# The third feed-forward layer's gather, addition and norm, batch by batch inside the last attention

## What was changed

Layer 2's expert phase now ends when its rows are stored. The gathers are issued by GpSimd in the attention's block, batch by batch: those of batches 0 and 1 first, those of batch b + 2 from its loop's step b, ahead of the scatters of batch b - 2. VectorE adds and norms a batch two steps ahead (`combine`, `pre_scale`), ScalarE takes the root and copies the turned tiles, TensorE turns them in the bank of the query. The block for the norm is no longer called for this attention. The output's bias, added to all of `x` at once by GpSimd before, is added by VectorE for each batch after the scaling. `Count.link` adds an instruction and waits for it.

```diff
@@ layer3_attention, TensorE @@
+                    pe.wait_ge(pre_kept, b + 1)
+                    nc.tensor.matmul(q_bank[:, 0:TOK], w[:, 0, :], c.xnT[:, TOK * b:TOK * b + TOK], start=True, stop=True).then_inc(proj_q, 1)
+
+                def turn_x(b):
+                    pe.wait_ge(pre_scaled, TPB * (b + 1))
+                    need(pe, full_q, b)
+                    need(pe, routes.kept, b - 2)
+                    for t in range(TPB):
+                        last = nc.tensor.transpose(q_bank[:, P * t:P * t + P], c.xn[:, TPB * b + t, :], c.ident[:, :])
+                    last.then_inc(pre_turned, 1)
...
+                turn_x(0)
                 project(0)
                 find_logits(0)
                 for b in range(B):
                     turn(b)
                     if b < B - 1:
+                        turn_x(b + 1)
                         project(b + 1)
@@ ScalarE @@
+                def pre_root(b):
+                    at = routes.tiles(b)
+                    act.wait_ge(pre_var, b + 1)
+                    nc.scalar.activation(c.std[:, at], c.rstd[:, at], ACT.Sqrt).then_inc(pre_std, 1)
+
+                def pre_keep(b):
+                    act.wait_ge(pre_turned, b + 1)
+                    nc.scalar.copy(c.xnT[:, TOK * b:TOK * b + TOK], q_bank[:, 0:TOK]).then_inc(pre_kept, 1)
...
                     if b < B - 1:
+                        pre_keep(b + 1)
                         project(b + 1)
...
                     if b >= 1:
                         routes.act_exp(act, b - 1)
+                    if b + 2 < B:
+                        pre_root(b + 2)
@@ VectorE @@
+                def combine(b):
+                    for n in range(2 * TPB * b, 2 * TPB * (b + 1)):
+                        dve.wait_ge(c.back_in[n % 8], 16 * ((NT + n) // 8 + 1))
+                        xs = c.x[:, TPB + n // 2, :]
+                        if n % 2:
+                            dve.wait_ge(back_used, n)
+                        nc.vector.scalar_tensor_tensor(out=xs, in0=back[:, n % 8, :], scalar=c.gate2[:, n // 2, n % 2:n % 2 + 1], in1=xs,
+                                                       op0=ALU.mult, op1=ALU.add).then_inc(back_used, 1)
+                    dve.wait_ge(back_used, 2 * TPB * (b + 1))
+                    for t in range(TPB * b, TPB * b + TPB):
+                        pre.add(c.take_stats(TPB + t))
+                    pre.wait()
+                    for t in range(TPB * b, TPB * b + TPB):
+                        pre.add(nc.vector.bn_aggr(c.mean_var[:, t, :], c.stats[:, TPB + t, :]))
+                    pre.wait()
+                    at = routes.tiles(b)
+                    nc.vector.tensor_scalar(c.rstd[:, at], c.mean_var[:, at, 1], EPS, None, ALU.add).then_inc(pre_var, 1)
+
+                def pre_scale(b):
+                    at = routes.tiles(b)
+                    dve.wait_ge(pre_std, b + 1)
+                    pre.link(nc.vector.reciprocal(c.rstd[:, at], c.std[:, at]))
+                    for t in range(TPB * b, TPB * b + TPB):
+                        nc.vector.tensor_scalar(c.xn[:, t, :], c.x[:, TPB + t, :], c.mean_var[:, t, 0:1],
+                                                c.rstd[:, t:t + 1], ALU.subtract, ALU.mult).then_inc(pre_scaled, 1)
+
+                def pre_bias(b):
+                    dve.wait_ge(pre_scaled, TPB * (b + 1))
+                    xs = c.x[:, TPB * b + TPB:TPB * b + 2 * TPB, :]
+                    nc.vector.tensor_tensor(xs, xs, bias_vo[:, 1:2, :].to_broadcast([P, TPB, P]), ALU.add).then_inc(bias_added, 1)
...
+                combine(0)
+                pre_scale(0)
                 keep_v(0)
+                combine(1)
                 maxima(0)
-                routes.dve_constants(dve)
+                pre_scale(1)
                 for b in range(B):
...
                     if b >= 1:
                         routes.dve_scale(dve, b - 1)
+                    pre_bias(b)
...
                     if b >= 2:
                         routes.dve_place(dve, b - 2)
+                    if b + 2 < B:
+                        combine(b + 2)
                     add_to_x(b)
                     routes.dve_variance(dve, b)
+                    if b + 2 < B:
+                        pre_scale(b + 2)
@@ GpSimd @@
-                pool.wait_ge(loaded, 48)
-                xs = c.x[:, TPB:, :]
-                nc.gpsimd.tensor_tensor(xs, xs, bias_vo[:, 1:2, :].to_broadcast([P, NT, P]), ALU.add).then_inc(bias_added, 1)
-                for b in range(B):
-                    routes.pool_scatter(pool, b)
+                def gather(b):
+                    for n in range(2 * TPB * b, 2 * TPB * (b + 1)):
+                        need(pool, back_used, n - 7)
+                        pool.indirect_dma_start(out=back[:, n % 8, :], out_offset=None, in_=c.rows_out2[:, :],
+                                                in_offset=bass.IndirectOffsetOnAxis(ap=c.pos2[:, n:n + 1], axis=0)).then_inc(c.back_in[n % 8], 16)
+
+                gather(0)
+                gather(1)
+                for b in range(B + 2):
+                    if b + 2 < B:
+                        gather(b + 2)
+                    if b >= 2:
+                        routes.pool_scatter(pool, b - 2)
@@ experts_phase, SyncE of layer 2 @@
+                if layer == 2:
+                    for k in range(4):
+                        sp.wait_ge(stored[k], 16 * T // 4)
@@ experts_phase, GpSimd and VectorE @@
-                if layer != 1:
+                if layer == 3:
                     gather(pool)
...
-                if layer != 1:
+                if layer == 3:
                     combine(dve)
@@ build @@
-            if phase not in (layer0_attention, layer2_attention):
+            if phase not in (layer0_attention, layer2_attention, layer3):
                 norm_phase(c, c.norms)
```

More of the change, by code:

```diff
@@ L119, in __init__ @@
         self.a1_in, self.e1_in = self.sem("a1_in"), self.sem("e1_in")
+        self.pos2, self.gate2 = self.sb("pos2", [P, 2 * NT], I32), self.sb("gate2", [P, NT, 2], F32)
+        self.rows_out2 = None
         self.wiping = False
@@ L1707, in layer3_attention @@
         headT = sb("headT", [P, TOK], F32)
+        back = sb("back", [P, 8, P], F32)
+        back_used, pre_step, pre_var, pre_std = sem("back_used"), sem("pre_step"), sem("pre_var"), sem("pre_std")
+        pre_scaled, pre_turned, pre_kept = sem("pre_scaled"), sem("pre_turned"), sem("pre_kept")
         loaded, biased = sem("loaded"), sem("biased")
@@ L1724, in _ @@
                 sp.dma_start(bias_vo[:, :, :], arg["a3_bias_vo"]).then_inc(loaded, 16)
+                zero_used(c, sp)
                 for b in range(B):
@@ L1740, in project @@
                     nc.tensor.matmul(k_bank[:, :], w[:, 1, :], ctxT[:, p, :], start=True, stop=True).then_inc(proj_k, 1)
-                    need(pe, full_q, b)
-                    need(pe, routes.kept, b - 2)
-                    nc.tensor.matmul(q_bank[:, 0:TOK], w[:, 0, :], c.xnT[:, TOK * b:TOK * b + TOK], start=True, stop=True).then_inc(proj_q, 1)
                     need(pe, full_v, b)
@@ L1825, in _ @@
                 act.wait_ge(biased, 1)
+                pre_root(0)
+                pre_keep(0)
                 project(0)
+                pre_root(1)
                 exps(0)
@@ L1857, in maxima @@
                         nc.vector.tensor_reduce(neg_max[:, b % 2, t:t + 1], l_bank[t][:, :], AX.X, ALU.max, negate=True).then_inc(max_done, 1)
+                pre = Count(dve, pre_step)
+                def combine(b):
[26 more added lines that the diff above has]
+                    nc.vector.tensor_tensor(xs, xs, bias_vo[:, 1:2, :].to_broadcast([P, TPB, P]), ALU.add).then_inc(bias_added, 1)
                 def add_to_x(b):
@@ L1861, in add_to_x @@
                     dve.wait_ge(inv_done, b + 1)
-                    dve.wait_ge(bias_added, 1)
+                    dve.wait_ge(bias_added, b + 1)
                     for t in range(TPB):
@@ L1870, in _ @@
                 dve.wait_ge(loaded, 48)
+                routes.dve_constants(dve)
+                combine(0)
+                pre_scale(0)
                 keep_v(0)
+                combine(1)
                 maxima(0)
-                routes.dve_constants(dve)
+                pre_scale(1)
                 for b in range(B):
@@ L1902, in _ @@
             def _(pool):
-                pool.wait_ge(loaded, 48)
-                xs = c.x[:, TPB:, :]
-                nc.gpsimd.tensor_tensor(xs, xs, bias_vo[:, 1:2, :].to_broadcast([P, NT, P]), ALU.add).then_inc(bias_added, 1)
-                for b in range(B):
-                    routes.pool_scatter(pool, b)
+                def gather(b):
[10 more added lines that the diff above has]
+                        routes.pool_scatter(pool, b - 2)
+        release_used(c)
 def layer3(c, arg):
@@ L1957, in experts_phase @@
             at_f = sb("at_f", [P, NT, K], F32)
-            gate = sb("gate", [P, NT, K], F32)
```

(9 more changed lines are left out.)

## The program it belongs to

```python
def _layernorm(x, axis=-1, eps=1e-05):
    m = jnp.mean(x, axis=axis, keepdims=True)
    v = jnp.var(x, axis=axis, keepdims=True)
    return (x - m) / jnp.sqrt(v + eps)
...
    x = x + _L2_ffn_ref(_layernorm(x, axis=-1), L2_ffn_gate, ...)          # top 2 of 8 experts
    x = x + _L3_xattn_ref(_layernorm(x, axis=-1), ctx_1024, ctx_1024, ...) # one head of 128, biases
    x = x + _L3_ffn_ref(_layernorm(x, axis=-1), L3_ffn_expert_sel, ...)    # top 4 of 64 experts
    return x
```

## The kernel as it stood

| | before |
|---|---|
| median of 3 runs | 1382.36 us (1379.46 to 1395.54) |
| profiled execution | 1381.12 us, span 1379.1 us |
| TensorE / VectorE / ScalarE / GpSimd busy | 920.8 / 692.9 / 463.4 / 481.5 us |
| stretch 1020 to 1062 (gather, addition): VectorE / GpSimd busy | 14.37 / 30.24 us, TensorE 0 |
| stretch 1062 to 1072 (norm): TensorE / VectorE / ScalarE busy | 3.76 / 5.09 / 5.37 us |
| stretch 1072 to 1109.3 (attention, before the first scatter): VectorE / GpSimd busy | 21.98 / 4.51 us |
| stretch 1109.3 to 1162 (attention, scatters): VectorE / GpSimd busy | 48.98 / 40.41 us |
| stretch 1162 to 1193 (positions, scatters): VectorE / GpSimd busy | 25.48 / 23.89 us |

### One profiled run, no edit

One profiled execution on the slowest core, in us unless ns is written; L12 is line 12 of the kernel. 1 busy time (PEld: TensorE's weight loads), 2 busy tenths in 40 slices (PEclk: granted clock), 3 DMA queues, 4 the chain that ended last, 5 costly groups with the idle time before them and its releaser, 6 DMA issues. The chain is left out here.

```text
span 1379.1 us, 22295 instructions
## 1 busy us (share of the span) xinstructions
PE 920.8 (67%) x6791; PEld 590.5 (43%) x6791; DVE 692.9 (50%) x2362; ACT 463.4 (34%) x970; POOL 481.5 (35%) x755
## 2 busy tenths in 40 slices
PE   2799998868978279954788873089950785099200
PEld 1133333244656159832333322079950553098200
DVE  5678888363233324345556544034434498566222
ACT  2277877641221112212445441012211454044000
POOL 2433340016510130042545431600035167543475
PEclk7599999968975589985657665589975897599655
DMA  6254563379999728513443410178831111177212
GB/s 206 66 173 150 162 202 93 108 284 418 418 396 407 303 95 233 159 44 96 132 154 119 126 62 13 49 208 234 241 102 42 56 60 52 60 209 216 71 51 68
DMA packets 122953, 218.62 MB, mean 159 GB/s; under 512 B 14714, under 2 KB 87180, under 8 KB 112980
## 3 DMA queue, kind: packets, MB, share of 16 engines
q1 hardware_dynamic: 111556, 196.71, 42.4%
q0 software_dynamic: 9216, 18.89, 4.7%
q10 hardware_dynamic: 2064, 1.57, 0.4%
HBM read 100.33 MB, written 116.39 MB: 157 GB/s over the span
## 5 line engine op out<-in xcount | busy, mean ns | idle before, releaser
L666 DVE TENSOR_REDUCE a_neg_max<-bank 128x1 f32<-128x512 f32 x256 | 163.0, 683 | 46.7 <-PE bank L861 44.6
L726 ACT ACTIVATE wb<-bank 128x512 f32<-128x512 f32 x256 | 145.3, 600 | 47.9 <-PE bank L883 47.4
L2053 POOL DMA_INDIRECT e_back<-rows_out,e_pos x48 | 45.4, 946 | 227.1 <-DMA rows_out<-e_y 213.0
L661 DVE CUSTOM_DVE_ANT_0 bank<-bank,a_tri 128x128 f32<-128x128 f32 (+1 forms) x256 | 84.2, 387 | 62.1 <-PE bank L856 61.5
L861 PE MATMUL bank<-a_KS,a_QS 48*128 48x512 bf16 x256 | 98.8, 419 | 11.3 <-issue 10.5
L883 PE MATMUL bank<-a_QS,a_KS 51*128 51x256 bf16 x512 | 93.7, 280 | 15.3 <-DMA a_QS<-a_m_rows 7.8
L2297 PE MATMUL bank<-ident,e_xs 128*128 128x128 f32 x192 | 39.0, 287 | 96.1 <-DMA e_xs<-rows_in 61.6
L2044 POOL DMA_INDIRECT rows_in<-xn,e_pos x48 | 46.4, 967 | 134.9 <-SPq L1117 86.7
L2372 DVE TENSOR_TENSOR e_hT<-e_silu,bank 128x512 f32<-128x512 f32 x64 | 44.0, 687 | 97.6 <-ACT e_silu L2348 83.7
L2348 ACT ACTIVATE e_silu<-bank 128x512 f32<-128x512 f32 x64 | 38.2, 597 | 160.5 <-PE bank L2311 160.5
L901 PE MATMUL bank<-wb,a_V 128*9 128x256 f32 x1024 | 80.2, 387 | 7.5 <-ACT wb L726 5.8
(11 more groups left out here) (338 smaller groups left out, 2095.9 us busy)
## 6 DMA issues: line engine op xcount, KB each, us to landing
rows<-wb SPq DMA_DIRECT2D x17, 4096.0 KB, 29.9
e_up_w<-in_f_w SPq DMA_DIRECT2D x64, 512.0 KB, 3.9
rows_in<-wa SPq DMA_DIRECT2D x8, 1024.0 KB, 9.5
wa<-in_f_w SPq DMA_DIRECT2D x8, 1024.0 KB, 7.6
rows_out<-e_y SPq DMA_DIRECT2D x32, 256.0 KB
a_KS<-a_k_dram SPq DMA_DIRECT2D x32, 192.0 KB
wa<-in_f_w SPq DMA_DIRECT2D x8, 768.0 KB, 7.3
wb<-in_f_w SPq DMA_DIRECT2D x8, 768.0 KB, 25.5
```

The source lines that it names most:

```text
L661: nc.vector.tensor_tensor_reduce(out=a_bank[n % 3][:, near], in0=a_bank[n % 3][:, near], in1=tri[:, :, :].rearrange("q n k -> q (n k)")[:, ...
L666: nc.vector.tensor_reduce(least, a_bank[(2 * n + t) % 3][:, :], AX.X, ALU.max, negate=True).then_inc(max_done, 1)
L726: nc.scalar.activation(E[:, h % EBUFS, 512 * u:512 * u + 512], b_bank[u][:, :], ACT.Exp).then_inc(exp_done, 1)
L2053: pool.indirect_dma_start(out=back[:, n % BACK, :], out_offset=None, in_=rows_out[:, :], in_offset=bass.IndirectOffsetOnAxis(ap=pos[:, n:n ...
```

## Measured

The edit hardly moved the run time (-0.38%).

| | before | after |
|---|---|---|
| median of 20 runs each | 1379.51 us | 1374.11 us |
| after to before | | 0.9962 (95% interval 0.9944 to 0.9981) |
| profiled execution, span | 1381.12, 1379.1 us | 1377.46, 1375.8 us |
| first gather | 1020.24 us | 1019.60 us |
| first maximum, from the first gather on | +60.20 us | +17.07 us |

By the ratio the kernel is 0.38% faster, 5.2 us of 1379.51. In the profiles the seam from the first gather to the expert layer's first matmul is 3.98 us shorter (182.65 - 178.67), so the change acts where it was meant to, but little of the 43 us by which the first maximum comes earlier is left.

The account below looks back on a forecast made before the run. The prediction took VectorE to end the attention last, with GpSimd close behind. A first maximum 46 us earlier, less 33 us given back (26 + 6 + 1), left 13 us: 1369 us, range 1357 to 1379.

Parts of the forecast that it names:

- VectorE's added work: Attention loop on VectorE: additions, statistics, root, scaling and bias for six batches, plus leftovers, give back about 26 us.
- the waits for gathers: VectorE's additions wait for gathers of batches 4 to 7 queued behind GpSimd's scatters, some 6 us in all.
- the 1 us for the query: Attention, query path: the query's added turn and copy were put at a cost of 1 us.
- first maximum earlier: Start of attention: first maximum near 1034.4 instead of 1080.44, 46 us earlier, with gather and separate norm off the path.
- That VectorE, not GpSimd, ends the stage: End of attention: VectorE ends last; GpSimd by itself would end at about 1173 and gain 20 us.
- its 3.75 us: VectorE per batch: four additions with waits, two statistics, aggregate, root, scaling and a bias addition, estimated at 3.75 us.
- VectorE's added instructions as the whole price: Attention on VectorE: added instructions alone set the loss; forecast priced them at about 26 us, no chance as a rival.
- The two queues in lockstep: GpSimd and VectorE: last six batches' additions each wait about 6 us more, 36 us; kernel about 1392 us; no separate chance.
- The expert stage should only shift: Expert stage behind the attention: should only shift in time; no size given.

## Review

### Why the prediction was wrong

It forecast 13 us (1369 against 1382.36, range 1357 to 1379); the median of 1374.11 lies in the range, but the gain was 5.2 us. The direction was right, the size was not, and that the median lies in the range is in part luck: VectorE's added work and the waits for gathers were priced 10 us too high together, which made up for part of what was missed elsewhere.

**Main cause.** The diff puts the turn of the next batch's x at the head of TensorE's work for that batch, ahead of the key and value products, which don't need x. The turn waits for VectorE's scaling (28.1 us in six of the loop's seven rounds), so the products start only then, at half the clock, and VectorE waits for the values in every round: 12.34 us in the loop, against 1.92 before. With the turn moved behind the products and nothing else changed, those waits fell to 0.67 us, VectorE's last position work came 8.2 us earlier, the expert layer's first matmul 8.05 us earlier, and the kernel took 1367.78 us, a ratio to before of 0.9899 (0.9850 to 0.9948) instead of 0.9962 (0.9944 to 0.9981). The step of the forecast that failed is the 1 us for the query, "the query's added turn and copy cost 1 us", against 10.4 us more waiting for the values alone: it looked at the query alone and not at what stands behind the turn in the same queue.

**The clock is part of it, by an estimate most of it.** After the wait of 5.67 us that ended at 1099.17 us, the stretch with the products (1099.17 to 1103.07 us) had a granted clock of 0.50, the lower level of 1.2 GHz; the stretch of the wait still shows 0.89. All 16 key products then took 1055 to 1062 ns, against a median of 595 ns before. With the products ahead of the turn they followed straight on other matmuls, at 1.00 in one round, and had a median of 595 ns again. The Trainium skill, TensorE: Matmul & The Clock Gate, section "HAM oscillation — how this bites in real kernels", says of a kernel whose short stretches of matmuls alternate with waits for DMA that each such wait lets the clock fall, so that every stretch starts slow again; the trace agrees, with the 0.89 and 0.50 above, though the wait here is for VectorE. What the order costs without the clock wasn't measured apart: one edit moved both. An estimate from rows: at 1.00 the two products took 1.91 us in the kernel with the turn moved back, and the turn took 0.38 us in another round of it, 2.3 us together; here VectorE got the values 4.14 us after the wait's end (1099.17 to 1103.31), having 2.3 us of work of its own meanwhile. By this estimate the same order would have left it nearly no wait in this round at the full clock. The loop's first round points the same way: its turn (1040.70 us) waited for nothing, its two key products still took 1.92 us instead of 1.02, and VectorE waited 2.12 us.

**Term by term**, from the first gather:

| | forecast | measured |
|---|---|---|
| first maximum earlier | 46 us | 43.1 us (60.20 to 17.07) |
| VectorE's added work | 26 us | 20.1 us busy (95.82 to 115.89) |
| additions waiting for gathers | 6 us | 1.5 us |
| turn and copy of the query | 1 us | 10.4 us for values; 1.4 for maxima and 1.1 for turned probabilities, which aren't shown to come from it |
| closing of the block | not named | 2.5 us |
| left | 13 us | 4.0 us at the expert layer's first matmul, 5.2 by the measured ratio |

The measured terms leave 2.1 us more than the 4.0: these lie in other gaps of VectorE, which weren't followed up.

**That VectorE, not GpSimd, ends the stage**: not quite. VectorE was busy for 115.89 of 148.56 us, and GpSimd waited for its positions up to the fifth batch. From there GpSimd's 32 scatters ran without a wait, and the last ended at 1185.66 us, 0.43 us after VectorE's last position work (0.42 before the change); which of the two held the end wasn't tested. VectorE's added work was priced too high, 26 us against 20.1, and that hid part of the other miss: the forecast had a bias addition in its 3.75 us for each of six batches and added all eight once more, some 2.5 us twice.

**VectorE's added instructions as the whole price**: wrong in the kernel as it stands. Without the eight bias additions (3.3 us of busy time) the stage kept its length, 165.61 against 165.63 us, since the waits for values grew by 0.36 us each. The other added instructions weren't tested.

**The two queues in lockstep** (gathers queued behind scatters, so that the additions of six batches wait 6 us each, 36 us in all): it did not come. The forecast put the gathers of four batches behind scatters; by the diff and the trace it is three, as 20 gathers run ahead of the first scatter. Its 36 us would also have ended by its own sum near 1405 us (13 - 36 is 23 us slower than 1382), not at the 1392 it gave. The additions waited 1.5 us in the loop, and with all gathers ahead of the scatters the stage was 0.8 us shorter and the ratio to before 0.9955 (0.9921 to 0.9989). GpSimd's round of eight scatters and four gathers, 15.6 us, was as slow as VectorE's round, which the values stretched to about 16 us. Only with the turn moved back did the gathers begin to show, with 3.98 us of waits.

**The first maximum**: forecast 14.2 us after the first gather, measured 17.07; with the products ahead of the turn 15.65. Half of the miss comes from the same order.

**"The expert stage should only shift"**: it didn't quite. VectorE's last position work came 6.5 us earlier, the expert layer's first matmul 4.0 us. GpSimd closes the block 2.6 us later after its last scatter, as the 32 gathers now lie in the same block; 16 spare gathers put into the kernel before made this way 1.32 us longer.

### What to carry to other kernels

When a step that waits for late data is put into an engine's queue, look at what stands behind it there: put the work that doesn't need that data ahead of it, even if both belong to the same tile. A large wait of an engine that is not the bottleneck (28.1 us of TensorE in the loop here) matters as soon as the bottleneck engine consumes what stands behind it, and it may cost the clock of that work as well. Before shaving the bottleneck's own instructions, see whether a wait stands right behind them; it will swallow what they give back.

### What the runs showed of the hardware

GpSimd's way from the start of its last scatter to the first load in the next block took 7.86 us with 64 indirect DMAs in the block, 9.18 with 80 and 10.49 in each of the four kernels with 96: 0.082 us for each, whether they were scatters at its end or spare gathers that had ended some 90 us earlier. What the engine does in that time the trace doesn't show (it says "issue"); that the closing grows with the count was shown with 16 spare gathers, the reason for it stays open. The kernel with spare gathers also waits for their semaphore at the end of the block; that this costs nothing wasn't tested apart.
